# Cross-attention block with a quantised FFN: transposed FFN tile in the bank of the down projection, centred residual on ScalarE, quantisation factors on GpSimd, and a new order of the work

### What is the reference?

```python
x = x + tanh(g_x) * mha(layernorm(x), ctx, ctx)           # softmax(q k^T / 4 + causal mask) v, then Wo
def act_quant(a):   s = 127 / max(max(|a|, axis=-1), 1e-5);  return round(a * s) / s
def bitlinear(a, w): return act_quant(a) @ ternary(w).T
n = layernorm(x)                                           # (x - mean) / sqrt(var + eps)
hidden = silu(bitlinear(n, w_gate)) * bitlinear(n, w_up)   # 256 -> 1024
x = x + tanh(g_f) * bitlinear(hidden, w_down)              # 1024 -> 256
```

### What was edited?

Five things change together.

1. T16 moves from bank 5 to bank 7. `gate_up(0)` no longer waits for `ht_ok`; the transposes into T16 wait for what else used bank 7 (`y_ok`, `x1_ok`, `v_ok`); PE's order becomes `gate_up(0)`, `down`.
2. The centring of the residual moves from GpSimd to ScalarE, with the sign turned: `xc` = mean - x1. The gate and up matrices are made with the sign turned too, so the products are as before. VectorE's instruction for -mean goes.
3. The factors X_FACTOR and H_FACTOR (128x1 each) move from VectorE to GpSimd, ahead of the two quantisations.
4. Orders. PE: `shifted_t(0)` before `out_proj`; in the even section `gate_up(1)` before `project_qk`, scores before `quant_t`, values 0 before 1. ScalarE: `tanh(0)` before `shift`, `project_qk` behind `tanh(1)`; in the odd section `values` before `project_v`. VectorE: `norm_stats` right behind the first `top`, `shift` behind the second `top`, `gated(0)` before `residual`, `row_scales` behind `gated(1)` in the even section and before it in the odd one.
5. GpSimd: `first_norm` before `centre` (even), `add_bias` between `centre` and `quantise` (odd).

```diff
...
-                    nc.scalar.activation(g_tern[:, n, :], g_nat[:, n, :], ACT.Copy, bias=-ROUND32).then_inc(tern, 1)
+                    sign = -1.0 if n < 2 else 1.0
+                    nc.scalar.activation(g_tern[:, n, :], g_nat[:, n, :], ACT.Copy, bias=-sign * ROUND32, scale=sign).then_inc(tern, 1)
...
-        T16 = bank(5).bitcast(F16)
+        T16 = bank(7).bitcast(F16)
...
                 def gate_up(c, half):
                     if half == 0:
                         pe.wait_ge(xqt_ok, c.tile(2))
-                        wait(pe, ht_ok, c.tile(3))
+                        wait(pe, h_ok[1], c.tile(3))
...
                 def hidden_t(c):
+                    wait(pe, y_ok, c.tile(4))
+                    pe.wait_ge(x1_ok, min(c.tile(2), N_SEQ))
+                    if c.s == 0 and c.spreads:
+                        pe.wait_ge(v_ok, c.even + 4)
                     pe.wait_ge(hq_ok, c.tile(3))
...
                 def down(c):
                     pe.wait_ge(ht_ok, c.tile(3))
-                    pe.wait_ge(x1_ok, min(c.tile(2), N_SEQ))
-                    if c.s == 0 and c.spreads:
-                        pe.wait_ge(v_ok, c.even + 4)
...
+                def centre(c):
+                    act.wait_ge(ln2_ag, c.tile(1))
+                    wait(act, xq_ok, c.tile(2))
+                    nc.scalar.activation(xc[:, :], x1[:, 1 - c.s, :], ACT.Identity, bias=mv2[:, 0:1], scale=-1.0).then_inc(xc_ok, 1)
...
                     wait(dve, ln2_rs, c.tile(2))
+                    wait(dve, xc_ok, c.tile(2))
                     nc.vector.bn_aggr(out=mv2[:, :], in_=st2[:, :]).then_inc(ln2_ag, 1)
                     dve.wait_ge(ln2_ag, c.tile(1))
-                    nc.vector.tensor_scalar(ln2[:, 0:1], mv2[:, 0:1], -1.0, None, ALU.mult)
...
                     nc.vector.reciprocal(row(sm, t, X_RCP), row(sm, t, X_SCALE)).then_inc(x_rcp_ok, 1)
-                    dve.wait_ge(x_rcp_ok, c.tile(1))
-                    nc.vector.tensor_scalar(row(sm, t, X_FACTOR), row(sm, t, X_RCP), ln2[:, 2:3], QMAX,
-                                            ALU.mult, ALU.mult).then_inc(x_factor_ok, 1)
...
-                    nc.gpsimd.tensor_scalar(xc[:, :], x1[:, t, :], ln2[:, 0:1], 1.0, ALU.add, ALU.mult).then_inc(xc_ok, 1)
...
                 def quantise(c):
                     t = 1 - c.s
+                    pool.wait_ge(x_rcp_ok, c.tile(1))
+                    nc.gpsimd.tensor_scalar(row(sm, t, X_FACTOR), row(sm, t, X_RCP), ln2[:, 2:3], QMAX,
+                                            ALU.mult, ALU.mult).then_inc(x_factor_ok, 1)
...
```

More of the change, by code:

```diff
@@ L630, in body @@
                         if c.attn:
+                            values(c, 0)
                             values(c, 1)
-                            values(c, 0)
                     else:
+                        if c.attn:
+                            scores(c.t, 1)
                         if c.ffn:
@@ L645, in body @@
                             out_t(c)
+                        if c.ffn:
+                            gate_up(c, 0)
                         if c.down:
                             down(c)
-                        if c.ffn:
-                            gate_up(c, 0)
+                        if c.attn:
+                            shifted_t(c, 0)
                         if c.outp:
@@ L733, in body @@
                 def body(c):
[L734 to L757, removed]
+                    if c.s == 0:
+                        if c.ffn:
+                            quant_t(c)
+                        if c.projects:
+                            inputs_t(c)
+                        if c.down:
+                            hidden_t(c)
+                        if c.outp:
+                            out_t(c)
+                        if c.ffn:
+                            tanh(c, 0)
+                        if c.attn:
+                            shift(c)
+                            exp(c, 0)
+                        if c.ffn:
+                            tanh(c, 1)
+                        if c.outp:
+                            centre(c)
+                        if c.projects:
+                            project_qk(c)
+                        if c.attn:
+                            exp(c, 1)
+                            values(c)
+                    else:
+                        if c.ffn:
+                            quant_t(c)
+                        if c.projects:
+                            inputs_t(c)
+                        if c.down:
+                            hidden_t(c)
+                        if c.outp:
+                            out_t(c)
+                        if c.ffn:
+                            tanh(c, 0)
+                        if c.attn:
+                            shift(c)
+                            exp(c, 0)
+                        if c.outp:
+                            centre(c)
+                        if c.ffn:
+                            tanh(c, 1)
+                        if c.projects:
+                            project_qk(c)
+                        if c.attn:
+                            exp(c, 1)
+                            values(c)
+                        if c.projects:
+                            project_v(c)
@@ L876, in body @@
                             top(c, 0)
-                            shift(c)
+                        if c.norm:
+                            norm_stats(c)
                         if c.outp:
@@ L885, in body @@
                             result(c)
[L886 to L889, removed]
                         if c.ffn:
@@ L894, in body @@
                         if c.outp:
+                            residual(c)
+                        if c.ffn:
+                            gated(c, 1)
+                        if c.outp:
                             row_scales(c)
                         if c.ffn:
-                            gated(c, 1)
                             hidden_scales(c)
@@ L968, in quantise_hidden @@
                 def quantise_hidden(c):
+                    pool.wait_ge(h_rcp_ok, c.tile(2))
+                    nc.gpsimd.tensor_scalar(row(sm, c.s, H_FACTOR), row(sm, c.s, H_RCP), row(sm, c.s, H_OWN), QMAX,
+                                            ALU.mult, ALU.mult).then_inc(h_factor_ok, 1)
                     pool.wait_ge(h_factor_ok, c.tile(2))
@@ L1008, in body @@
                             split_inputs(c)
+                        if c.norm:
+                            first_norm(c)
                         if c.outp:
```

35 lines of the change are left out of this document (10 added, 25 removed).

### What does the profiler show before the change?

The page is one execution under the profiler, slowest core; times in us unless marked ns, Lnnn a source line. Parts: engine busy times, 40 slices in busy tenths (PEclk is TensorE's granted clock), DMA queues, the critical chain, the costliest instruction groups (busy, mean ns, idle before and its releaser), DMA issues.

```text
span 1914.7 us, 45148 instructions
## 1 busy us (share of the span) xinstructions
PE 1618.2 (85%) x15430; PEld 1306.4 (68%) x15430; DVE 1568.8 (82%) x3481; ACT 1193.0 (62%) x2505; POOL 1130.4 (59%) x1745
## 2 busy tenths in 40 slices
PE   3688888888888888888888888888888888888874
PEld 2667767777776776777777776677677777677752
DVE  4388888888888888888888888888888888888884
ACT  2366666666666666666666666666666666666652
POOL 4556666656666566566665666656656666566621
PEclk9899999999999999999999999999999999999997
DMA  3322222222222322322222222232232222222200
GB/s 107 106 82 96 76 85 90 83 87 81 96 74 81 100 75 78 98 76 84 92 80 90 81 94 76 81 100 76 78 98 75 86 90 76 92 84 91 74 26 11
DMA packets 116595, 158.25 MB, mean 83 GB/s; under 512 B 14609, under 2 KB 66961, under 8 KB 116369
## 3 DMA queue, kind: packets, MB, share of 16 engines
q1 hardware_dynamic: 115088, 155.24, 24.6%
q10 hardware_dynamic: 1280, 0.14, 0.1%
HBM read 37.88 MB, written 16.78 MB: 29 GB/s over the span
## 4 chain that ended last, share of the span: by engine, by line
PE 48%; DVE 16%; issue 15%; ACT 15%; POOL 2%; POOLq 0%; ACTq 0%; DVEq 0%
PE psum L574 12%; PE psum L493 7%; PE psum L590 7%; ACT h_t L714 6%; PE psum L483 6%; PE psum L516 5%; PE psum L559 5%; DVE h L795 4%; DVE gu L791 4%; ACT prob_t L684 3%; PE psum L468 3%; DVE st L810 3%; DVE x L807 3%; PE psum L475 3%; ACT o_raw L720 2%
## 5 line engine op out<-in xcount | busy, mean ns | idle before, releaser
L768 DVE TENSOR_REDUCE row_max<-psum 128x8 f32<-128x1024 f32 x256 | 311.0, 1215 | 20.0 <-PE psum L475 19.5
L677 ACT ACTIVATE s_low<-psum,row_max 128x128 f32<-128x128 f32 x1024 | 279.6, 397 | 16.6 <-DVE row_max L768 16.5
L684 ACT ACTIVATE prob_t<-psum 128x1024 f32<-128x1024 f32 x256 | 262.3, 1025 | 32.0 <-PE psum L483 27.8
L483 PE MATMUL psum<-ident,s_low 128*128 128x128 f32 x2048 | 266.6, 274 | 0.2
L483 PEld LDWEIGHTS psum<-ident,s_low 128*128 128x128 f32 x2048 | 236.2, 142 | 24.9 <-DVE s_low L775 0.6
L971 POOL TENSOR_SCALAR hq<-h,sm 128x1024 f16<-128x1024 f32 x128 | 142.9, 1116 | 181.6 <-DVE sm L847 181.6
L791 DVE SCALAR_TENSOR_TENSOR gu<-th,psum 128x512 f32<-128x512 f32 x256 | 174.8, 683 | 84.3 <-ACT th L692 83.9
L692 ACT ACTIVATE th<-psum,sm 128x512 f32<-128x512 f32 x256 | 184.4, 720 | 80.5 <-PE psum L574 80.5
L951 POOL TENSOR_SCALAR xc<-x,ln 128x256 f32<-128x256 f32 x128 | 61.3, 479 | 282.9 <-DVE ln L816 282.9
L574 PE MATMUL psum<-wg_t,xq_t 128*128 128x512 f16 x512 | 154.9, 384 | 70.3 <-DVE h L795 70.3
L475 PE MATMUL psum<-k_stk,q_stk 128*128 128x256 f32 x1024 | 211.0, 328 | 0.0
(11 more groups left out here) (112 smaller groups left out, 3607.6 us busy)
## 6 DMA issues: line engine op xcount, KB each, us to landing
k_stk<-k_t SPq DMA_DIRECT2D x384, 128.0 KB, 2.3
q_stk<-q_t SPq DMA_DIRECT2D x192, 256.0 KB, 2.5
c_in<-in_ctx SPq DMA_DIRECT2D x64, 256.0 KB
x_in<-in_x SPq DMA_DIRECT2D x64, 256.0 KB
out<-y SPq DMA_DIRECT2D x128, 128.0 KB
g_nat<-in_L_ffn_w_gate SPq DMA_DIRECT2D x1, 1024.0 KB, 8.3
g_nat<-in_L_ffn_w_up SPq DMA_DIRECT2D x1, 1024.0 KB, 10.7
g_nat<-in_L_ffn_w_down SPq DMA_DIRECT2D x1, 1024.0 KB, 12.6
```

What stands on the lines that cost most here:

```text
L483: last = nc.tensor.transpose(S_B[half][:, n * P:(n + 1) * P], s_low[:, HPC * half + n, :], ident[:, :])
L677: last = nc.scalar.activation(s_low[:, HPC + n, :], S_B[1][:, n * P:(n + 1) * P], ACT.Identity, bias=row_max[:, HPC + n:HPC + n + 1])
L684: nc.scalar.activation(prob_t[:, HPC * half:HPC * (half + 1), :].rearrange("p h k -> p (h k)"), S_B[half], ACT.Exp).then_inc(p_ok[half], 1)
L768: nc.vector.tensor_reduce(out=row_max[:, HPC * half:HPC * (half + 1)], in_=S_B[half].rearrange("p (h k) -> p h k", k=P), axis=AX.X, op=ALU ...
```

### How fast was the old version?

| | us |
|---|---|
| median of three runs | 1917.84 |
| the profiled execution | 1916.38 |
| its span, first to last instruction | 1914.7 |
| granted TensorE clock, mean | 0.986 |

### Faster or slower?

Run time went down by 10.1%.

The changed kernel takes 1723.54 us (median of four runs, 1722.73 to 1725.06) where the one before takes 1917.93: a ratio of 0.8989, interval 0.8973 to 0.9004. It is 194.4 us faster; 157 were forecast (1759).

What follows compares the result with a forecast made beforehand. No single engine bounds the kernel; the ring through all of them does. A walk of 25.55, a second sum of 25.7 and 0.15 for tight places gave 25.85 us per pair, 157 off 1916.4: 1759 us, range 1718 to 1835.

Steps and rivals of the forecast that it cites:

- The ring and its cuts: Dependency loop through all engines from gate_up(1) to the next, 14.32 us round; the edit cuts it in several places.
- The even half: Odd section's gate_up(1) to the even one: gate_up(1) starts at 12.15 us where it takes 14.32 before.
- The odd half: Even gate_up(1) to the next odd one, 13.7 us in the forecast's signs; the next odd gate_up(1) comes at 25.55.
- `down` in the odd half: PE's down projection, counted 3.6 us after `hq` plus its factor (18.6), ends at 22.65; VectorE waits 0.1 for it.
- the walk: Following one pair through the new orders with durations and hand-overs from the trace: 25.55 us per pair.
- The 0.3 for places without margin: Additions to the pair: from 25.55 to 25.7 by the second sum, then 0.15 for two places, to 25.85 us.
- the second sum: VectorE's time per pair: busy 23.3, small gaps 0.9 and waits 1.5 make 25.7 us.
- two tight places: `x_in`'s load for norm_stats (31.1 against 31.9 due) and GpSimd's `split_inputs` (24.1, just when PE wants it); 0.15 us added.
- rival A: Better: the odd half's waits pack away and PE's work is the floor, 1699 to 1725 us; chance 0.1.
- B: GpSimd's `split_inputs` or `hq` come 0.5 to 0.8 late, 1807 to 1845 us; chance 0.2 with the late load.
- C: Slower: a late `x_in` load holds VectorE's norm_stats and adds its delay to every pair, 1980 us at 3.5; chance 0.05.
- D: Bank move gives nothing: gate_up(0) still waits for ScalarE's inputs copy, 1890 to 1916 us; chance 0.05.

Runs made afterwards that it cites:

- bank run: Changed kernel with T16 back in bank 5, so gate_up(0) waits for h_t again: 1838.2 us, against 1723.5 for the changed kernel.
- half maximum: Changed kernel with the hidden tile's row maximum taken over half of `h`, giving VectorE less work: 1720.7 us, against 1723.5.
- run without masks: Changed kernel without the causal mask's matmuls, so only PE has less work: 1700.8 us, against 1723.5.
- this run: Changed kernel with VectorE's residual ahead of gated(0) again, in both sections: 2066.1 us, against 1723.5.

### Why was the prediction right, and where its sizes were off?

*The ring and its cuts: right.* The even half was to take 12.15 us and took 12.18 (897.26 to 909.44). The bank run shows that gate_up(0) covers the wait for `h_t`, and the two swaps show that gated(0) ahead of the residual and tanh(0) ahead of the shift make the half short: undone, its step from gate_up(0) to gate_up(1) is 6.24 and 5.08 instead of 3.79.

*The odd half: mis-sized.* It was to take 13.4 and took 13.15. I added ScalarE's durations tanh(0), shift, exp(0), tanh(1) end to end, from 9.54 to 14.2. In the trace tanh(0) starts 906.70 - 897.26 = 9.44, and a neighbour starts 0.1 to 0.17 before the one ahead of it ends (shift 907.29 + 2.17 = 909.46, exp at 909.29), so exp(0) ends at 13.11 and not at 13.5. Then tanh(1) waits for gate_up(1), whose last matmuls end at 909.88 + 0.59 = 910.47, and ends at 13.94. From there on VectorE and PE are 0.2 to 0.3 earlier: some 14 to 16 us in 64 pairs.

*`down` in the odd half: right by luck.* The text counts it "by the same 3.6 after `hq`", but 18.6 + 3.6 and the 1.05 of `down` make 23.25, and the sum goes on with 22.65, as if the distance were 3.0. By the rule as stated, the walk would have been 0.6 longer, 38 us in 64 pairs. In the trace the distance is 918.67 - 915.49 = 3.18, and `down` ends at 22.45; the even section has 3.8. No row that I had noted gave the 3.0; the odd section of the kernel before has 3.24 (901.07 to 904.31).

*The 0.3 for places without margin: not needed.* From the walk's 25.55 the second sum led me to 25.7, and two tight places to 25.85; 19 us. VectorE waited for `x_in` 0.7 us in 47 pairs, three times, and PE never for `xn_t` (0.15 of margin). These two terms are nearly all of the 35 us between 1759 and 1723.5. The second sum misses by parts of either sign: VectorE's busy time is 22.95 and not 23.3, its waits (34.5 + 12.0 + 11.6 + 0.7)/47.4 = 1.24 and not 1.5, and the small gaps, of which I kept 0.9 for no measured reason, are 25.34 - 22.95 - 1.24 = 1.15.

*The bound: only half right.* The prediction made VectorE's queue the spine and expected it busy for 90% or more; it is 87%, PE is 93%, and the half maximum, which should have given 1.06 per pair by that reading, gave 0.04. The walk came out near all the same; I take it that both queues close within half a microsecond of each other. The pair of 25.3 lies just outside the case that I gave 0.6 (25.4 to 26.4), and the time of 1723.5 inside rival A's 1699 to 1725, which had 0.1. A named PE as the floor, and the run without masks says that PE does hold the pair; but A also wanted the waits of the odd half to pack away, and the 0.73 for the root is still there.

*Single durations.* Groups by form of the changed kernel, 300 to 1500 us (busy us, mean ns, idle before), for the earlier trace rows:

```profile
L717 ACT ACTIVATE xc<-x,mv 128x256 f32<-128x256 f32 x95 | 47.8, 503 | 2.4
...
L979 POOL TENSOR_SCALAR sm<-sm,ln 128x1 f32<-128x1 f32 x95 | 25.2, 265 | 59.4 <-DVE sm L860 54.6
```

The centring is above the upper bound of 0.479 that I had from the earlier trace rows. The estimate of 0.40 from the Trainium skill's "VectorE: DVE Perf Modes", section on the TRN2 errata, is too low; the Trainium skill's "ScalarE: Activation LUTs", section "Rules for kernel authors", budgets about 0.3 us per activation with a pointer bias plus 0.83 ns per element, an estimate of 0.51 for 256, and that agrees. It cost nothing that the waits show: no row of them has VectorE waiting for `xc`. The factor is 0.265, as taken.

*Rivals.* B did not come, since `split_inputs` ended at 921.01, 0.15 ahead of PE. C did not come: rows of the queue and VectorE, in the pair above and where the load did hold VectorE up:

```profile
899.54 0.56 SPq L411 DMA_DIRECT2D x_in<-in_x  x1
...
903.28 0.74 DVE L887 BATCH_NORM_STATS2 st<-x_in 128x6 f32<-128x256 f32 x2
...
1483.30 0.56 SPq L411 DMA_DIRECT2D x_in<-in_x  x1
...
1486.20 0.75 DVE L887 BATCH_NORM_STATS2 st<-x_in 128x6 f32<-128x256 f32 x2 [0.34 <-DMA x_in<-in_x]
```

Issue to use is 2.9 us where VectorE waits. The prediction's 2.4 to the last byte was 0.5 short; the estimate of up to 1.5 more by the Trainium skill's "DMA: Bandwidth & Descriptors", section "Anatomy of one DMA", was too long. In most pairs the use comes 3.7 to 3.8 after the issue, a margin of 0.8 to 0.9 as predicted; from 300 to 1500 us, 13 of 47 have a later issue that leaves 2.8 to 3.3, and in three of those VectorE waits. D did not come, as the bank run shows, but the wait that it named is there: gate_up(0)'s weight load stands 0.35 us in each half (32.4 in 93), in the code for ScalarE's copy of the inputs.

### What carries over to other kernels?

Where engines take hand-ordered queues and none is full, follow the ring through all of them and look for a step that stands ahead of another which the ring needs first; two such swaps here cost 123 and 343 us when undone, with all else as changed. A buffer moved to free an order and that order may each show little alone, so time them together before dropping either. Once queues are within half a microsecond per round, taking work from one that isn't the fullest gave almost nothing (0.04 of 1.06 us), and from the fullest about a third, be it work (0.35 of 0.9) or a wait (0.25 of 0.66).

### What did the hardware show that I had not expected?

A PE gap of 2.7 us in each pair costs more than itself: the granted clock is 0.63 over the next 4.3 us, and the matmuls there take 1.5 to 1.7 times as long, another 1.5 us per pair. The gaps of up to 1.3 us, in this run and in the one with tanh(0) late, leave it at 1.00. An ACTIVATE of 128x256 from SBUF with a pointer bias takes 0.503 us, where the same size from PSUM took 0.376 (a copy, with its type changed) and 0.42 was expected.
